# Expert weights and gathered rows turned on VectorE in 32x32 blocks, with the turned weights kept in memory for the second expert stage

**Profiler page.** The page is one execution under the profiler, slowest core; times in us unless marked ns, Lnnn a source line. Parts: engine busy times, 40 slices in busy tenths (PEclk is TensorE's granted clock), DMA queues, the critical chain, the costliest instruction groups (busy, mean ns, idle before and its releaser), DMA issues. The chain is left out here.

```text
span 8009.1 us, 129143 instructions
## 1 busy us (share of the span) xinstructions
PE 7684.8 (96%) x41168; PEld 6216.1 (78%) x41169; DVE 3354.2 (42%) x5606; ACT 2465.5 (31%) x4359; POOL 894.4 (11%) x1350
## 2 busy tenths in 40 slices
PE   5999999999999978999989999899999999999998
PEld 2788888888888866888767777678888888888886
DVE  8333333333333326666653344333333333333332
ACT  6222222222222214555542222222222222222221
POOL 0111111111111110000000000011111111111111
PEclk9999999999999998999989999999999999999999
DMA  8434444444444421111122222344344344444442
GB/s 307 142 141 142 149 148 139 149 140 145 148 149 143 156 87 70 47 47 47 47 82 87 107 110 97 122 152 148 136 156 149 135 146 144 147 140 153 150 147 87
DMA packets 308589, 1028.99 MB, mean 128 GB/s; under 512 B 24098, under 2 KB 24610, under 8 KB 304160
## 3 DMA queue, kind: packets, MB, share of 16 engines
q1 hardware_dynamic: 175456, 587.51, 20.2%
q0 software_dynamic: 114624, 406.90, 15.0%
q10 hardware_dynamic: 18432, 33.56, 1.1%
HBM read 816.07 MB, written 239.08 MB: 132 GB/s over the span
## 5 line engine op out<-in xcount | busy, mean ns | idle before, releaser
L76 PE MATMUL m_ps_u<-m_w_hi,m_x_hi 128*128 128x512 f32 x2112 | 895.4, 424 | 10.5 <-issue 9.8
L76 PE MATMUL m_ps_g<-m_w_hi,m_x_hi 128*128 128x512 f32 x2112 | 895.9, 424 | 4.7 <-DVE m_x_lo L884 4.7
L76 PE MATMUL m_ps_o<-m_w_hi,m_m_hi 128*128 128x512 f32 x2112 | 880.2, 417 | 7.9 <-issue 7.9
L78 PE MATMUL m_ps_o<-m_w_hi,m_m_lo 128*128 128x512 f32 x2112 | 838.7, 397 | 0.0
L77 PE MATMUL m_ps_o<-m_w_lo,m_m_hi 128*128 128x512 f32 x2112 | 837.9, 397 | 0.0
L77 PE MATMUL m_ps_g<-m_w_lo,m_x_hi 128*128 128x512 f32 x2112 | 837.6, 397 | 0.0
L77 PE MATMUL m_ps_u<-m_w_lo,m_x_hi 128*128 128x512 f32 x2112 | 836.7, 396 | 0.0
L78 PE MATMUL m_ps_g<-m_w_hi,m_x_lo 128*128 128x512 f32 x2112 | 835.9, 396 | 0.0
L78 PE MATMUL m_ps_u<-m_w_hi,m_x_lo 128*128 128x512 f32 x2112 | 835.2, 395 | 0.0
L884 DVE TENSOR_TENSOR m_x_lo<-m_ps_x,m_x_hi 128x1024 fp32r<-128x1024 f32 x268 | 328.3, 1225 | 1139.9 <-ACT m_x_hi L839 1139.9
L839 ACT CAST m_x_hi<-m_ps_x 128x1024 fp32r<-128x1024 f32 x268 | 272.1, 1015 | 1290.2 <-PE m_ps_x L730 1290.2
(11 more groups left out here) (270 smaller groups left out, 14023.0 us busy)
## 6 DMA issues: line engine op xcount, KB each, us to landing
m_gate_nat<-n_L_ffn_gate_weight_dram SPq DMA_DIRECT2D x64, 2048.0 KB, 7.7
m_up_nat<-in_L_ffn_up_weight_dram SPq DMA_DIRECT2D x64, 2048.0 KB, 7.7
m_down_nat<-n_L_ffn_down_weight_dram SPq DMA_DIRECT2D x64, 2048.0 KB, 10.9
attention_weights<-s_prob_t ACTq DMA_DIRECT2D x128, 256.0 KB, 2.4
v_prob_t<-attention_weights SPq DMA_DIRECT2D x32, 1024.0 KB, 5.8
r_x_rows<-in_L_attn_x_dram SPq DMA_DIRECT2D x8, 2048.0 KB, 8.5
normalized_rows<-r_x_rows SPq DMA_DIRECT2D x8, 2048.0 KB, 6.6
s_xt<-after_first_moe SPq DMA_DIRECT2D x32, 512.0 KB, 3.3
```

The costliest lines, as they stand in the source:

```text
L76: nc.tensor.matmul(out, x_hi, w_hi, start=start, stop=False)
L78: return nc.tensor.matmul(out, x_lo, w_hi, start=False, stop=stop)
```

**Old kernel.**

- median of 3 runs: 8000.51 us (7999.35 to 8005.12)
- the profiled execution: 8010.78 us, span 8009.1 us, granted clock 0.985
- TensorE matmuls busy: 7684.8 us, 96%
- VectorE busy: 3354.2 us, 42%
- ScalarE busy: 2465.5 us, 31%
- GpSimd busy: 894.4 us, 11%
- 183 to 2790 us (first expert stage): TensorE 2591.5, VectorE 958.1, ScalarE 695.9, GpSimd 413.5 us busy; DMA share 0.42, 146 GB/s
- 5195 to 7985 us (second expert stage): TensorE 2763.4, VectorE 1017.4, ScalarE 735.8, GpSimd 440.2 us busy; DMA share 0.41, 144 GB/s

**Reference program.**

```python
def _L0_ffn_ref(hidden_states, gate_weight, up_weight, down_weight, topk_idx, topk_weight):
    ...            # 4096 rows, top 4 of 32 experts, H = 1024, I = 512
    xs = x[tok_sorted]
    g = ragged_dot(xs, swapaxes(gate_weight, 1, 2), group_sizes)      # (32, 512, 1024)
    u = ragged_dot(xs, swapaxes(up_weight, 1, 2), group_sizes)
    hmid = silu(g) * u
    o = ragged_dot(hmid, swapaxes(down_weight, 1, 2), group_sizes)    # (32, 1024, 512)
    o = o * flat_weight[perm][:, None]
    return zeros.at[tok_sorted].add(o)

x = x + 0.5 * _L0_ffn_ref(_layernorm(x), ...)
x = x + _L0_attn_ref(_layernorm(x), ...)
x = x + 0.5 * _L0_ffn_ref(_layernorm(x), ...)
```

**Patch.** Weights are loaded with their rows split over four groups of 32 partitions, in pieces of 256 numbers (gate, up) or 128 (down), by four transfers to one buffer `nat`. VectorE turns them by 32x32 blocks into `turned`, in four instructions of 128x1024 a unit; ScalarE and VectorE split them from SBUF, with 128x1024 an instruction. In the first expert stage each turned unit (gate, up or down of one expert) is stored; the second stage loads it and turns no weights. The rows are gathered by four indirect transfers of 256 numbers a row and turned by one VectorE instruction. The middle still goes through TensorE, now into its own PSUM buffer.

```diff
-            gate_nat = sb("gate_nat", [P, IB, D])
-            up_nat = sb("up_nat", [P, IB, D])
-            down_nat = sb("down_nat", [P, DB, I])
+            UNIT = 8 * BANK
+            PAIRS = 4
+            gate_d = self.gate.rearrange("e (b s) (a h) -> e a s b h", s=Q, a=4)
+            up_d = self.up.rearrange("e (b s) (a h) -> e a s b h", s=Q, a=4)
+            down_d = self.down.rearrange("e (b s) (a i) -> e a s b i", s=Q, a=4)
+            if turns:
+                nat = sb("nat", [P, UNIT])
+            def load_nat(sp, source, e):
+                rows = ...
+                for a in range(4):
+                    dst = nat[a * Q:(a + 1) * Q, :].rearrange("s (b h) -> s b h", b=source.shape[3])
+                    sp.dma_start(dst, rows[a]).then_inc(nat_in, 16)
+            turned = [sb(f"turned_{kind}", [P, UNIT]) for kind in "gud"]
...
             @block.sync
+                def next_unit(kind_before, e_before, source=None, e=None, store=True):
+                    sp.wait_ge(turned_done[kind_before], e_before * PAIRS + PAIRS)
+                    if source is not None:
+                        load_nat(sp, source, e)
+                    if store:
+                        sp.dma_start(unit_rows(kind_before, e_before), turned[kind_before][:]).then_inc(
+                            copied[kind_before], 16)
+                def load_turned(kind, e, first=False):
+                    if not first:
+                        sp.wait_ge(lo_done[kind], e * PAIRS)
+                    sp.dma_start(turned[kind][:], unit_rows(kind, e)).then_inc(copied[kind], 16)
+                if turns:
...
+                    with sp.Fori(1, E - 2) as j:
+                        next_unit(GATE, j + 1, up_d, j + 1)
+                        next_unit(UP, j + 1, down_d, j)
+                        next_unit(DOWN, j, gate_d, j + 2)
...
             @block.gpsimd
-                    nc.gpsimd.indirect_dma_start(
-                        xg[t.par][:], None, self.xn, bass.IndirectOffsetOnAxis(ap=x_at[t.par][:], axis=0),
-                    ).then_inc(xg_in[t.par], 16)
+                    for b in range(4):
+                        nc.gpsimd.indirect_dma_start(
+                            xg[t.par][:, b * 256:(b + 1) * 256], None, self.xn.rearrange("n (a h) -> (n a) h", a=4),
+                            bass.IndirectOffsetOnAxis(ap=x_at[t.par][:, b:b + 1], axis=0)).then_inc(xg_in[t.par], 16)
...
             @block.tensor   # turn_gu, turn_dn and turn_x are gone
+                def down(e):
                     for h in range(2):
                         for k in range(IB):
                             w = GU + 2 * k + h
-                            if e_next is not None:
-                                turn_gu(e_next, DB + h * IB + k)
+                            if h == 0 and k % 2 == 0:
+                                pe.wait_ge(lo_done[DOWN], e * PAIRS + (k + 2))
...
             @block.vector
+                def turn(kind, e, first=False):
+                    u = unit(kind, e)
+                    dve.wait_ge(nat_in, u * 64 + 64)
+                    if not first:
+                        dve.wait_ge(copied[kind], e * 16)
+                        dve.wait_ge(lo_done[kind], e * PAIRS)
+                    for i in range(PAIRS):
+                        ...
+                        nc.vector.transpose(dst, src).then_inc(turned_done[kind], 1)
+                def turn_x(t, first=False):
+                    ...
+                    nc.vector.transpose(xt[:].rearrange("p k (b s) -> p b k s", s=Q),
+                                        xg[t.par][:].rearrange("p (b k r) -> p b k r", b=4, r=Q)).then_inc(xt_done, 1)
+                def tile(t, last=False):
+                    def body(e_next, e_down):    # e_next: its tiles begin with t+1; e_down: its tiles begin with t
+                        if not last:
+                            x_parts(At(t.n + 1, None, 1 - t.par))
+                        if e_next is not None:
+                            lo(GATE, e_next)
+                        dve.wait_ge(silu_done, t.n + 1)
+                        dve.wait_ge(gu_done, t.n + 1)
+                        nc.vector.tensor_tensor(by_block(mid), by_block(mid), by_column(ps_u), ALU.mult).then_inc(mid_done, 1)
+                        if turns and e_down is not None:
+                            turn(UP, e_down + 1)
+                        if e_next is not None:
+                            lo(UP, e_next)
+                        dve.wait_ge(mhi_done, t.n + 1)
+                        nc.vector.tensor_tensor(m_lo[:]..., ps_m[:], m_hi[:]..., ALU.subtract).then_inc(mlo_done, 1)
+                        if not last:
+                            turn_x(At(t.n + 2, t.half + 1, t.par))
+                        if not first:
+                            accumulate(t.n - 1)
+                        if e_down is not None:
+                            if turns:
+                                turn(DOWN, e_down, first)
+                            lo(DOWN, e_down)
+                        if turns and e_next is not None:
+                            turn(GATE, e_next + 1)
```

More of the change, by code:

```diff
@@ L45 @@
 EPS = 1e-5
+Q = 32
 ROUND = 12582912.0
@@ L174, in build @@
             self.attn = dram("attention_weights", (NT, P, HEADS * P))
+            self.turned_w = [dram(f"turned_weights_{kind}", (E, P, 8 * BANK)) for kind in "gud"]
             self.out_rows = self.out.rearrange("b s h -> (b s) h")
@@ L552, in _, with moe @@
                 pe.nop().then_inc(slots_done, 1)
-    def moe(self, name, target, before=None):
+    def moe(self, name, target, routing=None):
         nc = self.nc
+        turns = routing is not None
         with self.phase() as ctx:
             sb = lambda n, shape, dt=F32: self.sb(ctx, f"{name}_{n}", shape, dt)
-            gate_nat = sb("gate_nat", [P, IB, D])
-            up_nat = sb("up_nat", [P, IB, D])
-            down_nat = sb("down_nat", [P, DB, I])
[L564 to L575, removed]
+            UNIT = 8 * BANK
[5 more added lines that the diff above has]
+                nat = sb("nat", [P, UNIT])
+                nat_in, = self.sems(ctx, name, "nat_in")
+            def load_nat(sp, source, e):
+                rows = source[e] if isinstance(e, int) else source[bass.ds(e, 1)].rearrange("o a s b h -> (o a) s b h")
+                for a in range(4):
+                    dst = nat[a * Q:(a + 1) * Q, :].rearrange("s (b h) -> s b h", b=source.shape[3])
+                    sp.dma_start(dst, rows[a]).then_inc(nat_in, 16)
+            if turns:
+                routing(lambda sp: load_nat(sp, gate_d, 0))
+            turned = [sb(f"turned_{kind}", [P, UNIT]) for kind in "gud"]
@@ L597, in moe @@
-            xg_in = self.sems(ctx, name, "xg_in0", "xg_in1")
[L598 to L604, removed]
+            (x_at_set, sums_at_set, xt_done, xhi_done, xlo_done, gate_done, gu_done, silu_done, mid_done,
+             mt_done, mhi_done, mlo_done, down_done, added, sums_in, stored) = self.sems(
+                ctx, name, "x_at_set", "sums_at_set", "xt_done", "xhi_done", "xlo_done", "gate_done",
+                "gu_done", "silu_done", "mid_done", "mt_done", "mhi_done", "mlo_done", "down_done", "added", "sums_in",
+                "stored")
@@ new lines, in moe, with by_block, by_column @@
+            xg_in = self.sems(ctx, name, "xg_in0", "xg_in1")
+            hi_done = self.sems(ctx, f"{name}_hi", *"gud")
+            lo_done = self.sems(ctx, f"{name}_lo", *"gud")
+            copied = self.sems(ctx, f"{name}_copied", *"gud")
+            turned_done = self.sems(ctx, f"{name}_turned", *"gud")
+            GATE, UP, DOWN = range(3)
+            def by_block(a):
+                return a[:].rearrange("p (k a r) -> p k a r", k=IB, r=Q)
+            def by_column(a):
+                return a[:].rearrange("p (a k r) -> p k a r", k=IB, r=Q)
@@ new lines, in block_of, with turned_pair, unit_rows, unit @@
+            def block_of(kind, i):
+                return slice(kind * 8 + 2 * i, kind * 8 + 2 * i + 2)
+            def turned_pair(kind, i):
+                return turned[kind][:, i * 2 * BANK:(i + 1) * 2 * BANK]
+            def unit_rows(kind, e):
+                rows = self.turned_w[kind]
+                return rows[e] if isinstance(e, int) else rows[bass.ds(e, 1)].rearrange("o p w -> (o p) w")
+            def unit(kind, e):
+                if isinstance(e, int) and kind != DOWN and e == 0:
+                    return kind
+                return e * 3 + (-1, 0, 4)[kind]
@@ L610, in switch_at, with expert_of @@
             def switch_at(eng, n):
                 return eng.value_load(self.switch[0:1, bass.ds(n, 1)], min_val=1, max_val=OLD)
+            def expert_of(eng, n):
+                return eng.value_load(self.expert[0:1, bass.ds(n, 1)], min_val=0, max_val=E - 1)
             def when(eng, cond, then, otherwise=None):
@@ L624, in used_count, with while_used, by_switch @@
```

(183 more changed lines are left out.)

101 lines of the change are left out of this document (43 added, 58 removed).

**Outcome.** The edit saved 2.3% of the run time.

| | before | after |
|---|---|---|
| median | 7999.93 us (7998.37 to 8005.12, 4 runs) | 7818.80 us (7814.52 to 7823.30, 4 runs) |
| ratio after to before, 95% interval | | 0.9773 (0.9756 to 0.9789) |
| profiled execution: span, granted clock | 8009.1 us, 0.985 | 7821.5 us, 0.938 |
| TensorE matmuls busy | 7684.8 us | 6803.4 us |
| VectorE, ScalarE, GpSimd busy | 3354.2, 2465.5, 894.4 us | 3938.4, 2336.0, 1981.2 us |

What follows compares the result with a forecast made beforehand. TensorE was taken to bound both expert stages. Removing 660 us of weight blocks and 236 us of row turns left a floor of about 7104 us; 496 us of first-stage waits made 7600 us, range 7320 to 7880.

Steps and rivals of the forecast that it cites:

- Transposes stand between matmuls: Both expert stages: TensorE is busy almost without a gap, so removed transposes all lie on the path, 660 and 236 us.
- the forecast's own terms: Both expert stages: 24 weight blocks for 32 experts save 660 us, 268 turns of rows save 236 us.
- VectorE turns 128x1024 in about 1.2 us: VectorE's new work: a transpose estimated at a subtraction's 1.2 us, leaving it under three quarters busy.
- each load waits for a turn and the next turn for a load: First stage, one natural buffer for three units: down ready at 44.9 us, wanted at 28.5, about 16 us wait.
- 8.7 forecast: First stage: the next gate unit is turned about 8.7 us after the end of an expert's last middle transposes.
- The up load lands about 10 us after its issue: First stage: up, in smaller pieces than the 7.7 us load, lands about 10 us later, turned by 23.6 us.
- the 14.0 us forecast for it: First stage: down load, in pieces a quarter as long as those that took 10.9 us, put at 14 us.
- the forecast counted 31: First stage: TensorE waits some 16 us for each of 31 experts, about 500 us in all.
- A wait costs its own length: First stage: the waits enter the sum as 496 us added to the 7104 us floor.
- 7104 us are left: Whole kernel: the floor after 660 us of weight blocks and 236 us of row turns are removed.
- If small pieces took over 20 us to land: First stage, with 4-byte transposes at twice the subtraction's time: wait above 30 us an expert, about 8080 us; slower's chance 0.06.

**Why the prediction was right in its mechanism and wrong in its size.**

The main cause of the outcome: the transposes taken off TensorE were worth some 960 us by estimate (491 us in the second stage, and 468 us in the first: it lost 298 us with 767 us of waits and restarts in it), and most of that went again in the first stage, where TensorE stood still for 693.8 us, 21.7 us an expert, until the down weights had come through one natural buffer after the up weights, and ran its first matmuls after each wait at the lower clock, for another 73 us. With down loaded and turned ahead of up, and nothing else changed, those waits fell to 160.9 us and the kernel from 7818.80 to 7326.35 us.

- *Transposes stand between matmuls, so taking them off TensorE pays in full.* Right. Eight transposes a tile put back on TensorE made a tile of the second stage 0.87 us longer, 17.31 to 18.18 us, and the kernel 193 us slower. The second stage fell from 2793.1 to 2302.2 us. Of these 491 us the forecast's own terms, halved, give 448 (330 for the weights, 118 for the rows); the start of the stage, where the first expert's weights were turned before any product, is part of the rest, which no run took apart.
- *VectorE turns 128x1024 in about 1.2 us and keeps pace in the second stage.* Right: 1.21 us, and in the second stage TensorE was busy 2288.5 of 2302 us. The Trainium skill, "VectorE: DVE Perf Modes", in "The three transpose paths", says that VectorE transposes 32x32 blocks only; the layout of this change, with rows split over four groups of partitions and columns taken in another order, works around that, and the product comes out whole; the trace shows the time of a turn and not its blocks. Per 128x128 VectorE needs 1.15 / 8 = 0.14 us (four turns in 4.6 us), TensorE 0.87 / 8 = 0.11: the gain is in which engine is free, not in speed.
- *In the first stage each load waits for a turn and the next turn for a load, and TensorE waits for down.* Right, with the order of events as forecast: the gate turn ended 8.2 us after the middle transposes, for 8.7 forecast, and the wait ended when half of down's low parts were done.
- *The up load lands about 10 us after its issue.* This is the step that failed. It took 16.2 us. Down took the 14.0 us forecast for it; that it came out is luck in part, as it was put down to the small pieces, and whole rows alone took 1.2 us off it, one transfer of them a further 3.1. The 6.2 us more, less half a microsecond by which the gate turn was early, make the wait 22 and not 16 us an expert. In all the waits were 694 and not 496 us, 198 of the 219 us by which the time missed; some 22 of the 198 are a thirty-second wait, as the forecast counted 31. Of the cause: with whole rows in place of 1 KB pieces the up load took 2.0 us less; with those whole rows in one transfer to 128 partitions in place of four to 32 it took a further 3.6 us less, 10.6 us, near the forecast; with the store left out the waits stayed at 692.3 us. What the forecast left out was thus the four narrow transfers, more than the pieces that it spoke of. Up to 1.5 us of the 3.6 are their longer issue; the rest is the transfers' number or their narrowness, which no run separates. The Trainium skill, "SBUF — State Buffer", in "Door 1: The DMA port swizzle", says that DMA bandwidth depends on how many of 16 ports the partitions reach, and by its map each of the four groups of 32 partitions reaches eight. The rates agree in direction, 211 GB/s with four transfers and 293 with one, all traffic counted; no run here shows the ports themselves, and this reading was not tested against the others.
- *A wait costs its own length.* It costs more. TensorE ran at the lower clock for its first matmuls after a wait, 0.43 us apart and not 0.235, some 1.6 us in one restart; over the first stage it was busy 73 us longer than over the second, with the same products. This was not in the sum. Shorter waits do not save it: with down turned ahead of up the waits were 160.9 us, and TensorE was still busy 82 us longer in the first stage.
- *With all the counted transposes taken off, 7104 us are left.* Measured time less waits and restarts is 7818.8 - 693.8 - 73 = 7052 us, so this floor was 52 us too high, which by luck took back part of the other two misses: 198 + 73 - 52 = 219.
- *If small pieces took over 20 us to land, or a transpose twice the subtraction's time, the kernel would be slower.* Neither came: 16.2 and 14.0 us, and 1.21 us.

**What to carry to other kernels.**

Work moved off the busiest engine pays only where its results come in time; write down the chain of load, turn and split with its latest date before counting the saved instructions. If several units share one buffer, fill it in the order in which they are needed: here that order alone was worth 492 us, more than the change itself. One transfer to all 128 partitions beat four transfers to 32 partitions each by a quarter of the landing time, so a layout that needs the split should be priced with it. Here pauses of about 5 us cost as much in slow restarts as pauses of 22 us, so shortening a wait gave back only its length; no run here removed the waits wholly.

**What the runs showed of the hardware that was not expected.**

- Four transfers of 512 KB to 32 partitions each landed in 14.2 and 12.8 us, and one of the same 2 MB to 128 partitions in 10.6 and 9.7 us, with the same pieces.
- A 2 MB store issued behind a load on the same queue did not make the load later: 692.3 us of waits without the stores, 693.8 with them.
- After a stand of 21.7 us TensorE restarted at a granted clock of 0.51, and after one of only 4.86 us, in the kernel with down turned ahead of up, at 0.50; TensorE's matmuls took 82 us longer in the first stage than in the second with the short stands, and 73 us longer with the long ones.
- GpSimd's issue of four gathers of 1 KB rows a tile in place of one of 4 KB rows took 1184 us of its busy time, at 1.1 us each, and was hidden: of TensorE's waits in the listing only two of 70.9 us together, for the low part of the rows, can go back to a gather.
